# Own edges on the diagonal block of the adjacency, and means stored by partition, in a graph network block

## The chip, the core and the metric

The kernel runs on one core of a Trainium2 chip. The metric is the time of one execution on the device in microseconds (us), the median of several runs. Engines are named as in the profile: PE (TensorE, with PEld for its weight loads), DVE (VectorE), ACT (ScalarE), POOL (GpSimd) and SP (SyncE).

## The reference

3125 nodes have 128 features each, and 53125 edges, sorted by destination: 25000 random edges in both directions and one edge from each node to itself (its own edge). Two blocks follow one another, each with a residual and a layer norm.

```python
deg = segment_sum(ones, dst); deg_inv = where(deg > 0, 1 / max(deg, 1), 0)
mean_agg(h) = segment_sum(h[src], dst) * deg_inv
sage(h, Ws, Wn, b) = h @ Ws + mean_agg(h) @ Wn + b
x = layernorm(x + sage(relu(sage(x, W_self1, W_neigh1, b1)), W_self2, W_neigh2, b2))
# second block: per edge one of 3 relations, relation 1 scaled by (edge_weight + 1) / 2
out = segment_sum(x[src] @ W[type].T (scaled), dst) + x
x = layernorm(x + relu(batchnorm(out)))
```

## The kernel before

Nodes are cut into 25 tiles of 125. Edges are first brought into buckets: for each destination tile, one bucket for every source tile and one for the own edges (26 keys, the own key last), each of at most 128 edges. This sort stands at the front and isn't timed here part by part.

**The build of the adjacency and the first aggregate** (about 147 to 291 us). For each destination tile t, DVE writes one-hot matrices of source and destination places (`tile_hot`, L1050) in two halves, 14 keys and 12 keys. Each half has a single buffer, so it waits until PE has used that of tile t - 1 (`first_used` for the first half, `self_ready` for the second). PE (`build`, L1512) multiplies them into 25 blocks of 125 x 125 counts in PSUM (L1531), four to a bank, plus a column with the count of own edges (L1521). ACT copies the banks into `adj` (L690 is its copy helper) and the counts into `self_count` (L722). PE then multiplies the 25 blocks of tile t - 1 by the features, held as a high and a low half and a column of ones (`aggregate`, L1544, into one of two banks). The first tiles are written out on PE, and the others stand in a loop of two tiles a trip, in which `adj` is addressed by a register. On DVE, `mean` (L1072) of tile t - 2 stands behind the one-hots of tile t. It computes the inverse degree (L1077, L1080), copies it (L1082), multiplies it by the count of own edges (`self_inv`, L1083), scales the low half (L1084), adds the high half (L1087), and adds `self_inv` times the node's own features (L1092), after a wait for the store of the mean two tiles before.

SP stores each mean to DRAM (`store_mean`, L510), node by node. The whole set is loaded again in two parts (L520, tiles 0 to 13, and L526, tiles 14 to 24) into `means`. That memory is the one-hots' own: the first part waits for `first_used` of the last tile, the second for `self_ready`. SP's instructions run in order: the stores of the last three means stand behind the first load.

**The first convolution** (about 295 to 349 us), 25 tiles in a pipeline on PE written out in full (L1561): two transposes (L1567, L1568; the second reads `means`), four products into the hidden layer (L1575 to L1578), two products with `w2` (L1584, L1585). ACT copies and applies relu. DVE (`self_part`, L1114) adds the self term and the bias to `x_sb` (L1120, L1122), adds `self_inv` times the neighbour product g (L1124, since own edges aren't in `adj`), and splits g in two halves (L1125, L1128). The results overwrite `means` tile by tile. PSUM has five slots for this pipeline.

**The second convolution** (about 349 to 442 us): per tile 25 products of `adj` with the two halves of g (L1599), layer norm, transpose, product with the relation weights (L1610), and a store of the row to `y_table`.

**The dense stage** (about 442 to 768 us): destination tiles alternate. For even ones PE builds weighted blocks and uses them, key by key (`use`, L1643, products at L1653 to L1655; the own key, the last, reads `x1_self`, which ACT copies). For odd ones POOL gathers rows of `y_table` (L640, 18 indirect DMAs a tile) and PE sums them (L1677).

Of the kernel before, what the change touches and what calls it, by code (L numbers as in the profile page):

```python
# [24 lines left out]
F32 = mybir.dt.float32  # L25
# [27 lines left out]
def gnn_block(nc, x, edges, ew, w_self1, w_neigh1, b1, w_self2, w_neigh2, b2,  # L53
# [35 lines left out]
    with ExitStack() as ctx:  # L89
# [37 lines left out]
        means_dram = nc.dram_tensor("means_dram", (N, F), F32).ap()  # L127
# [21 lines left out]
        self_count = sb("self_count", [P, TILES])  # L149
        self_inv = sb("self_inv", [P, TILES])  # L150
# [63 lines left out]
        MEANS_FIRST = PLACES * 2 * SPLIT[0] // (2 * F)  # L214

# [10 lines left out]
        ones_r = sb("ones_r", [RANKS, 1], BF16)  # L226
# [98 lines left out]
        self_ready = sem("self_ready")  # L325
# [3 lines left out]
        mean_ready = sem("mean_ready")  # L329
        mean_stored = sems("mean_stored", 2)  # L330
        MEANS_IN = sems("MEANS_IN", 2)
# [149 lines left out]
        def _(sp):  # L481
# [17 lines left out]
            with sp.If(fits):  # L499
# [8 lines left out]
                mean_rows = means_dram.rearrange("(t p) f -> p t f", p=P)  # L508
# [17 lines left out]
                sp.dma_start(means[:, MEANS_FIRST:TILES, :], mean_rows[:, MEANS_FIRST:TILES, :]).then_inc(MEANS_IN[1], 16)  # L526
# [56 lines left out]
        def _(pool):  # L583
# [11 lines left out]
            nc.gpsimd.memset(ones_r[:], 1.0)  # L595
# [75 lines left out]
        def _(act):  # L671
# [16 lines left out]
            with act.If(fits):  # L688
# [26 lines left out]
                with act.Fori(0, TILES) as t:  # L715
# [161 lines left out]
        def _(dve):  # L877
# [58 lines left out]
            step(V.tensor_scalar(dst_n, src_hi, -1.0, float(TILES), ALU.mult, ALU.add))  # L936
            step(V.tensor_tensor(dst_n, dst_n, is_self, ALU.mult))
            step(V.tensor_tensor(dst_n, dst_n, src_hi, ALU.add))
            step(V.scalar_tensor_tensor(out=bucket_of, in0=dst_n, scalar=1.0, in1=is_in, op0=ALU.add, op1=ALU.mult))
# [66 lines left out]
            with dve.If(fits):  # L1006
# [65 lines left out]
                def mean(t, u, fresh=False):  # L1072

                    s = t * 4
# [21 lines left out]
                def both_hots(t):  # L1096

                    for h in range(2):
                        dve.wait_ge((first_used, self_ready)[h], t + 1)
                        tile_hot(t, h)  # L1100
# [695 lines left out]
```

## Time and profile before

| | us |
|---|---|
| median of 3 runs (lowest, highest) | 770.97 (770.58, 771.17) |
| the profiled execution, its own time | 769.71 |
| its span in the trace | 768.1 |
| PE busy, DVE busy in the span | 617.8, 595.8 |
| ACT busy, POOL busy in the span | 361.8, 274.5 |

In a timeline row the columns are start in us, duration in us, engine, line, operation, output <- input with shapes, and the count of merged instructions; in brackets is the engine's idle time before it and what ended it. A row of merged instructions is as long as from the first's start to the last's end.

### The profile page before, as it was taken

How to read it: one execution, taken by the hardware profiler on the slowest of the kernel's cores; microseconds unless marked ns; L12 is line 12 of the kernel's file. 1: busy time of each engine (PE TensorE's matmuls, PEld its weight loads, DVE VectorE, ACT ScalarE, POOL GpSimd, SP SyncE). 2: the span in 40 equal slices, each digit the busy share in tenths (PEclk: the TensorE clock that was granted, in tenths of full speed). 3: DMA queues.
4: the chain of work that ended last, by engine and by line, in shares of the span. 5: the costliest groups of instructions: out<-in, count | busy, mean ns of one | idle time of the engine just before them, and what ended most of it. 6: DMA issues, size and time to landing. Idle time of an engine off the chain costs nothing.

```text
span 768.1 us, 19324 instructions
## 1 busy us (share of the span) xinstructions
PE 617.8 (80%) x5755; PEld 561.7 (73%) x5755; DVE 595.8 (78%) x1346; ACT 361.8 (47%) x1268; POOL 274.5 (36%) x278
## 2 busy tenths in 40 slices
PE   0062266599888897998999899979998889988995
PEld 0030155598788887998898688979898889988985
DVE  4799899989999983665689849876887966887672
ACT  4100021365565653662333487636765566655752
POOL 2454000000000000000000058777777777777772
PEclk9996655589999999999999999989999999999999
DMA  3600100000000003000321111112111111111121
GB/s 98 68 5 4 37 0 0 36 8 13 10 10 13 10 27 86 3 1 2 100 96 53 60 55 39 47 55 59 45 54 54 52 54 48 54 54 54 44 56 38
DMA packets 36444, 30.79 MB, mean 40 GB/s; under 512 B 14223, under 2 KB 32450, under 8 KB 36402
## 3 DMA queue, kind: packets, MB, share of 16 engines
q0 software_dynamic: 7936, 14.66, 7.2%
q1 hardware_dynamic: 23714, 15.29, 7.0%
q10 hardware_dynamic: 4752, 0.33, 0.6%
q8 instruction: 21, 0.34, 0.2%
q14 instruction: 21, 0.17, 0.1%
HBM read 20.90 MB, written 9.36 MB: 39 GB/s over the span
## 4 chain that ended last, share of the span: by engine, by line
POOL 28%; PE 27%; issue 20%; DVE 17%; DMA 3%; ACT 2%; DVEq 1%; SPq 1%; PEldq 0%; POOLq 0%; ACTq 0%
POOL big L640 28%; PE ps L1599 9%; PE ps L1502 4%; DVE pairs L1050 2%; PE ps L1610 2%; DVE big L1022 2%; DMA pairs<-means_dram 1%; PE ps L1584 1%; PE ps L1585 1%; DVE big L960 1%; ACT big L677 1%; PE ps L1677 1%; DVE slots L1087 1%; DMA big<-in_edges 1%; PE ps L1544 1%
## 5 line engine op out<-in xcount | busy, mean ns | idle before, releaser
L690 ACT ACTIVATE big<-ps 125x125 f32<-125x125 f32 (+3 forms) x864 | 265.3, 374 | 116.3 <-PE ps L1531 57.7
L640 POOL DMA_INDIRECT big<-y_table,big x216 | 240.5, 1113 | 125.6 <-issue 125.6
L1655 PE MATMUL ps<-big,x_sb 125*128 125x125 f32 x650 | 125.3, 274 | 0.0
L586 POOL IOTA big<- 128x256 f16 (+4 forms) x6 | 4.7, 794 | 315.0 <-PE ps L1599 314.6
L1655 PEld LDWEIGHTS ps<-big,x_sb 125*128 125x128 f32 x650 | 97.5, 190 | 3.6
L1653 PE MATMUL ps<-big 125*128 125x250 f16 x338 | 91.6, 271 | 5.0 <-ACT big L690 5.0
L1639 PE MATMUL ps<-big 128*128 128x250 f16 x338 | 93.5, 280 | 0.7 <-ACT features L690 0.6
L1050 DVE TENSOR_TENSOR pairs<-slots 128x3584 bf16<-128x3584 f16 (+1 forms) x50 | 92.3, 1886 | 1.7 <-issue 1.6
L1654 PE MATMUL ps<-big 125*128 125x250 f16 x338 | 90.7, 268 | 0.0
L1544 PE MATMUL ps<-features,big 125*125 125x257 f16 x625 | 83.7, 291 | 0.0
L690 ACT ACTIVATE slots<-ps 128x125 f32<-128x125 f32 (+6 forms) x125 | 26.1, 246 | 117.9 <-PE ps L1502 107.8
L1544 PEld LDWEIGHTS ps<-features,big 125*125 (+1 forms) x625 | 77.8, 134 | 1.8 <-issue 0.2
L1599 PEld LDWEIGHTS ps<-pairs,big 125*125 (+1 forms) x625 | 71.0, 139 | 9.6 <-issue 3.9
L1599 PE MATMUL ps<-pairs,big 125*125 125x256 f16 x625 | 73.7, 276 | 2.6 <-DVE pairs L1128 2.6
L1640 PE MATMUL ps<-big 128*128 128x125 f16 x338 | 74.5, 220 | 0.0
L1641 PE MATMUL ps<-big 128*128 128x125 f16 x338 | 74.4, 220 | 0.0
L1677 PE MATMUL ps<-big 128*125 128x128 f32 x432 | 56.6, 294 | 17.3 <-DMA big<-y_table,big 17.3
L1677 PEld LDWEIGHTS ps<-big 128*125 128x125 f32 x432 | 54.7, 207 | 18.9 <-DMA big<-y_table,big 17.4
L1234 DVE TENSOR_SCALAR big<-big 128x125 f32<-128x125 f32 x216 | 67.1, 364 | 0.0
L1531 PE MATMUL ps<-pairs 128*128 128x125 bf16 x625 | 46.6, 226 | 16.8 <-DVE pairs L1050 12.7
L1502 PE MATMUL ps<-big 128*128 128x104 f16 (+1 forms) x450 | 34.1, 256 | 32.0 <-DVE big L1022 31.1
L1531 PEld LDWEIGHTS ps<-pairs 128*128 128x128 bf16 x625 | 38.4, 101 | 24.9 <-DVE pairs L1050 14.7
(223 smaller groups left out, 1054.7 us busy)
## 6 DMA issues: line engine op xcount, KB each, us to landing
y_table<-features SPq DMA_DIRECT2D x25, 187.5 KB
big<-y_table,big POOLq DMA_INDIRECT x216
x_sb<-in_x SPq DMA_DIRECT2D x1, 1562.5 KB
means_dram<-slots SPq DMA_DIRECT2D x25, 62.5 KB
out<-big SPq DMA_DIRECT2D x12, 125.0 KB
pairs<-means_dram SPq DMA_DIRECT2D x1, 875.0 KB
pairs<-means_dram SPq DMA_DIRECT2D x1, 687.5 KB
slots_dram<-slots SPq DMA_DIRECT2D x1, 650.0 KB, 3.2
```

The lines of the kernel that those rows point to most:

```text
L640: pool.indirect_dma_start(out=feat_t[:, u, j * F:(j + 1) * F], out_offset=None, in_=y_table, in_offset=bass.IndirectOffsetOnAxis(ap=idx_t[ ...
L690: copy = lambda o, a: nc.scalar.activation(o, a, ACT.Copy)
L1050: return V.tensor_tensor(both_hot[h].rearrange("p f (g n c) -> p (f g) n c", n=PLACES, c=2), every_place(place_iota, w), by_place(hot_plac ...
L1531: last = mm(ps[:, at:at + P], s_hot[:, b // 2, :, b % 2], d_hot[:, b // 2, 0:P, b % 2], start=True, stop=True)
L1544: last = mm(bank(6 + u, 0, 2 * F + 1)[0:P, :], adj[:, one(t), b * P:(b + 1) * P].rearrange("p a n -> p (a n)"), xhl[:, b, 0:2 * F + 1], st ...
L1599: last = mm(conv_bank(k, 0, 2 * F)[0:P, :], adj[:, one(t), b * P:(b + 1) * P].rearrange("p a n -> p (a n)"), ghl[:, b, :], start=(b == 0), ...
L1639: mm(ps[:, o:o + 2 * P], hot(0), pair, start=True, stop=True)
L1640: mm(ps[:, o + 2 * P:o + 3 * P], hot(0), hot(3)[:, 0:P], start=True, stop=False)
L1653: mm(ps[:, HIGH:HIGH + 2 * P], high, a02[:, at, :], start=first, stop=last)
L1654: mm(ps[:, LOWER:LOWER + 2 * P], lower_part, a02[:, at, :], start=first, stop=last)
L1655: mm(ps[:, FULL:FULL + P], x1_self[:, u, :] if last else x_sb[:, b, :], a1[:, at, :], start=first, stop=last).then_inc(block_used, 1)
L1677: last = mm(ps[0:P, GATHERED:GATHERED + F], dst_t[:, u, j * P:(j + 1) * P], feat_t[:, u, j * F:(j + 1) * F], start=(j == 0), stop=(j == J ...
```

## The change

Own edges get the first key. Their block is accumulated in PSUM onto the block of source tile t (the diagonal block of `adj`), so `adj`, the degree column and both aggregates contain them; the column of counts, `self_count` and `self_inv` go away. The mean is two operations after the inverse degree, and `self_part` has four operations instead of five. For tiles 13 to 24 the diagonal block belongs to the second half: PE starts the own block at the end of the first half and closes the sum as the first product of the second half. For tile 24, whose bank is shared with the first group, the own block comes last of all. PE's loop over the build is written out for all tiles, and `adj` is addressed there without a register. Means lie in DRAM by partition, and are loaded in three parts: tiles 0 to 3 and 4 to 13, one behind the other, and 14 to 24. In the dense stage the own key is used first.

```diff
-        means_dram = nc.dram_tensor("means_dram", (N, F), F32).ap()
+        means_dram = nc.dram_tensor("means_dram", (P, TILES * F), F32).ap()
...
+        MEANS_SHARES = (0, 4, MEANS_FIRST, TILES)
...
+                def load_means(n):
+                    tiles = slice(*MEANS_SHARES[n:n + 2])
+                    sp.dma_start(means[:, tiles, :], means_dram.rearrange("p (t f) -> p t f", f=F)[:, tiles, :]).then_inc(MEANS_IN[n], 16)
...
-                    sp.dma_start(means_dram[bass.ds(t * P, P), :], mean_out[:, u, :]).then_inc(mean_stored[u], 16)
+                    sp.dma_start(means_dram[:, bass.ds(t * F, F)], mean_out[:, u, :]).then_inc(mean_stored[u], 16)
...
-                sp.dma_start(means[:, 0:MEANS_FIRST, :], mean_rows[:, 0:MEANS_FIRST, :]).then_inc(MEANS_IN[0], 16)
+                load_means(0)
+                load_means(1)
                 for t in range(TILES - 3, TILES):
                     store_mean(t, t % 2)
-                sp.wait_ge(self_ready, TILES + 1)
+                sp.wait_ge(second_used, TILES + 1)
...
+                load_means(2)
...
-                    act.wait_ge(self_ready, t + 2)
-                    copy(adj[:, one(t), (TILES - 1) * P:TILES * P], ps[0:P, 0:P].rearrange("p (a f) -> p a f", a=1))
-                    copy(self_count[:, one(t)], ps[0:P, 4 * P:4 * P + 1]).then_inc(blocks_kept, 1)
+                    act.wait_ge(second_used, t + 2)
+                    act.wait_ge(first_used, t + 2)
+                    copy(adj[:, one(t), (TILES - 1) * P:TILES * P],
+                         ps[0:P, 0:P].rearrange("p (a f) -> p a f", a=1)).then_inc(blocks_kept, 1)
...
-                    V.tensor_scalar(rstd[:, u:u + 1], sums(2 * F, 2 * F + 1),
-                                    self_count[:, one(t)], 1.0, ALU.add, ALU.max).then_inc(conv_step, 1)
+                    V.tensor_scalar(rstd[:, u:u + 1], sums(2 * F, 2 * F + 1), 1.0, None, ALU.max).then_inc(degree_step, 1)
...
-                    V.tensor_tensor(self_inv[:, one(t)], self_count[:, one(t)], rstd[:, u:u + 1], ALU.mult)
...
-                    V.scalar_tensor_tensor(out=low[:, u, :], in0=sums(0, F), scalar=rstd[:, u:u + 1], in1=low[:, u, :],
-                                           op0=ALU.mult, op1=ALU.add).then_inc(conv_step, 1)
-                    dve.wait_ge(conv_step, s + 4)
+                    dve.wait_ge(conv_step, t + 1)
                     if not fresh:
                         dve.wait_ge(mean_stored[u], (t - u) * 8)
-                    V.scalar_tensor_tensor(out=mean_out[:, u, :], in0=x_sb[:, one(t), :].rearrange("p a f -> p (a f)"),
-                                           scalar=self_inv[:, one(t)], in1=low[:, u, :],
+                    V.scalar_tensor_tensor(out=mean_out[:, u, :], in0=sums(0, F), scalar=rstd[:, u:u + 1], in1=low[:, u, :],
                                            op0=ALU.mult, op1=ALU.add).then_inc(mean_ready, 1)
...
-                    V.scalar_tensor_tensor(out=xt, in0=g, scalar=self_inv[:, one(t)], in1=xt, op0=ALU.mult, op1=ALU.add)
...
+                        tiles = list(range(h * SPLIT[0] - h, h * SPLIT[0] + w - 1))
+                        late = t == TILES - 1
+                        if h == 1 and t in tiles and not late:
+                            tiles.remove(t)
+                            tiles.insert(0, t)
...
+                        for s in tiles:
+                            if s % 4 == 0 or (s == t and h == 1):
+                                wait_bank(s)
+                            if s == t and h == 0:
+                                block(t, 0, True, False)
+                            last = block(s, s + 1 - h * SPLIT[0], s != t or late, s != t or not late)
...
+                        if h == 0:
+                            if t > tiles[-1] and not late:
+                                wait_bank(t // 4 * 4)
+                                last = block(t, 0, True, False)
+                            if not late:
                                 last.then_inc(first_used, 1)
+                            first = block
+                        elif late:
+                            first(t, 0, False, True).then_inc(first_used, 1)
...
-                with pe.Fori(1, TILES // 2) as i:
-                    for u in range(2):
-                        build(i * 2 + (u + 1))
-                        aggregate(i * 2 + u, u)
+                for t in range(1, TILES):
+                    build(t)
+                    aggregate(t - 1, (t - 1) % 2)
...
-                    if last:
+                    if first:
                         high, lower_part = (x1hl[:, one(q * 2), c:c + F].rearrange("p a f -> p (a f)") for c in (0, F))
                         pe.wait_ge(self_copied, q + 1)
                     else:
-                        high, lower_part = (x1hl[:, b, c:c + F] for c in (0, F))
+                        high, lower_part = (x1hl[:, b - 1, c:c + F] for c in (0, F))
```

## Rows read from the trace of the kernel before

**Rows 1.** The page, the chain that ended last, shares of the span by engine.

```profile
POOL 28%; PE 27%; issue 20%; DVE 17%; DMA 3%; ACT 2%; DVEq 1%; SPq 1%; PEldq 0%; POOLq 0%; ACTq 0%
```

**Rows 2.** Windows: stretch, its length, engines' busy us, PE clock, DMA share, GB/s.

```profile
240.00:270.00 30.00, 26.89 (x272) 24.74 (x270) 27.33 (x48) 17.30 (x44) 0.00 (x0) 1.00 0.04 11
...
299.00:346.00 47.00, 47.00 (x331) 43.02 (x331) 31.28 (x116) 28.85 (x95) 0.00 (x0) 1.00 0.08 20
```

**Rows 3.** Timeline of the build, 205 to 219 us, DVE's instructions.

```profile
204.91 0.21 DVE L1077 TENSOR_SCALAR rstd<-ps,self_count 125x1 f32<-125x1 f32 x1
...
205.44 0.15 DVE L1082 COPY deg_inv<-rstd 125x1 f32 x1
205.55 0.16 DVE L1083 TENSOR_TENSOR self_inv<-self_count,rstd 125x1 f32 x1
205.62 0.34 DVE L1084 TENSOR_SCALAR slots<-ps,rstd 125x128 f32<-125x128 f32 x1
...
206.00 0.35 DVE L1087 SCALAR_TENSOR_TENSOR slots<-ps,rstd,slots 125x128 f32<-125x128 f32 x1
206.60 0.35 DVE L1092 SCALAR_TENSOR_TENSOR slots<-x_sb,self_inv,slots 125x128 f32<-125x128 f32 x1 [0.25 <-DVE slots L1087]
206.87 3.69 DVE L1050 TENSOR_TENSOR pairs<-slots 128x3584 bf16<-128x3584 f16 x2
...
210.47 0.21 DVE L1077 TENSOR_SCALAR rstd<-ps,self_count 125x1 f32<-125x1 f32 x1
...
212.60 3.69 DVE L1050 TENSOR_TENSOR pairs<-slots 128x3584 bf16<-128x3584 f16 x2 [0.17 <-issue]
```

**Rows 4.** The same timeline, PE's instructions.

```profile
209.39 0.98 PE L1531 MATMUL ps<-pairs 128*128 128x125 bf16 x14 [0.32 <-issue]
...
211.29 3.37 PE L1544 MATMUL ps<-features,big 125*125 125x257 f16 x25
```

**Rows 5.** Timeline from 264 to 310 us: the end of the build, the load, the first convolution.

```profile
283.36 0.29 SPq L520 DMA_DIRECT2D pairs<-means_dram  x1
...
283.87 0.81 PE L1531 MATMUL ps<-pairs 128*128 128x125 bf16 x11 [0.54 <-DVE pairs L1050]
...
287.91 2.76 PEld L1544 LDWEIGHTS ps<-features,big 125*125 125x125 bf16 x25 [0.20 <-issue]
...
294.94 0.44 PE L1567 MATMUL ps<-ident,x_sb 125*128 125x125 f32 x1 [4.03 <-DMA pairs<-means_dram]
...
299.25 0.60 PE L1584 MATMUL ps<-w,slots 128*125 128x256 f32 x2
```

**Rows 6.** Windows while the first part of the means loads, and after it.

```profile
287.90:291.00 3.10, 2.98 (x26) 2.76 (x25) 1.61 (x8) 0.00 (x0) 0.00 (x0) 1.00 0.38 95
296.00:297.00 1.00, 0.86 (x5) 0.86 (x5) 0.00 (x0) 0.47 (x2) 0.00 (x0) 0.50 0.13 33
```

**Rows 7.** The page's DMA issues: queue, count, size, us from issue to landing.

```profile
big<-slots_dram SPq DMA_DIRECT2D x1, 650.0 KB, 4.0
pairs<-means_dram SPq DMA_DIRECT2D x1, 875.0 KB
```

**Rows 8.** DMA queues from 299 to 346 us: packets, MB, share of 16 engines.

```profile
q8 instruction: 2, 0.03, 0.4%
```

**Rows 9.** Timeline from 338 to 362 us: the end of the first convolution.

```profile
346.70 0.35 DVE L1124 SCALAR_TENSOR_TENSOR x_sb<-ps,self_inv,x_sb 125x128 f32 x1
346.97 0.28 DVE L1125 TENSOR_TENSOR slots<-ps,pairs 125x128 f32<-125x128 f32 x1
...
349.35 10.07 PE L1599 MATMUL ps<-pairs,big 125*125 125x256 f16 x75 [2.56 <-DVE pairs L1128]
...
359.26 2.75 PEld L1599 LDWEIGHTS ps<-pairs,big 125*125 125x125 bf16 x25
```

**Rows 10.** Timelines of two steps of the dense stage, PE's sums of gathered rows.

```profile
606.97 4.23 PE L1677 MATMUL ps<-big 128*125 128x128 f32 x36 [2.13 <-DMA big<-y_table,big]
...
632.05 5.88 PE L1677 MATMUL ps<-big 128*125 128x128 f32 x36 [2.11 <-DMA big<-y_table,big]
```

More of the change, by code:

```diff
@@ L1512, in build, with wait_bank @@
                 def build(t):
+                    at = lambda s: s // 4 % (GROUPS - 1) * BANK + s % 4 * P
+                    def wait_bank(s):
+                        if s == TILES - 1:
+                            pe.wait_ge(blocks_kept, t * GROUPS + (GROUPS + 1))
+                        elif s // 4 == 0:
+                            pe.wait_ge(blocks_kept, t * GROUPS + GROUPS)
+                        else:
+                            pe.wait_ge(blocks_kept, t * GROUPS + (s // 4 + 1))
                     for h, w in enumerate(SPLIT):
@@ new lines, in block @@
+                        def block(s, b, start, stop, s_hot=s_hot, d_hot=d_hot):
+                            return mm(ps[:, at(s):at(s) + P], s_hot[:, b // 2, :, b % 2], d_hot[:, b // 2, 0:P, b % 2],
+                                      start=start, stop=stop, skip_group_check=(s == t))
+                        tiles = list(range(h * SPLIT[0] - h, h * SPLIT[0] + w - 1))
[3 more added lines that the diff above has]
+                            tiles.insert(0, t)
@@ new lines, in build @@
+                        group_ends = {g: [s for s in tiles if s // 4 == g][-1] for g in range(GROUPS - 1)
+                                      if 4 * g + 3 in tiles}
+                        for s in tiles:
[4 more added lines that the diff above has]
+                            last = block(s, s + 1 - h * SPLIT[0], s != t or late, s != t or not late)
+                            if s == group_ends.get(s // 4):
+                                last.then_inc(blocks_ready, 1)
+                            if s == tiles[-1] and h == 1:
+                                last.then_inc(second_used, 1)
@@ L1536, in build @@
+                        if h == 0:
[3 more added lines that the diff above has]
+                            if not late:
                                 last.then_inc(first_used, 1)
-                def aggregate(t, u, fresh=False):
+                            first = block
+                        elif late:
+                            first(t, 0, False, True).then_inc(first_used, 1)
@@ L1540, in aggregate @@
+                def aggregate(t, u):
                     pe.wait_ge(blocks_kept, t * GROUPS + 2 * GROUPS)
-                    if not fresh:
+                    if t > 1:
                         pe.wait_ge(mean_ready, t - 1)
                     for b in range(TILES):
-                        last = mm(bank(6 + u, 0, 2 * F + 1)[0:P, :],
-                                  adj[:, one(t), b * P:(b + 1) * P].rearrange("p a n -> p (a n)"),
+                        last = mm(bank(6 + u, 0, 2 * F + 1)[0:P, :], adj[:, t, b * P:(b + 1) * P],
@@ L1550, in _ @@
                 build(0)
-                for t in (1, 2):
+                for t in range(1, TILES):
                     build(t)
-                    aggregate(t - 1, (t - 1) % 2, fresh=True)
-                with pe.Fori(1, TILES // 2) as i:
-                    for u in range(2):
-                        build(i * 2 + (u + 1))
-                        aggregate(i * 2 + u, u)
+                    aggregate(t - 1, (t - 1) % 2)
                 aggregate(TILES - 1, 0)
@@ L1565, in _ @@
                         pe.wait_ge(bank_free, t + 1)
-                        pe.wait_ge(MEANS_IN[int(t >= MEANS_FIRST)], 16)
+                        pe.wait_ge(MEANS_IN[sum(t >= first for first in MEANS_SHARES[1:3])], 16)
                         nc.tensor.transpose(conv_bank(k, 0, P), x_sb[:, t, :], ident[0:P, 0:P])
```

57 lines of the change are left out of this document (14 added, 43 removed).

## The prediction, made before the changed kernel was run

> **What bounds the kernel now.** I read the chain that ended last first [rows 1]: POOL, PE, "issue" and DVE share it, so no engine bounds the whole and each stage has to be read alone. The windows by stage come second [rows 2]: while the adjacency is built (240 to 270 us) VectorE is busy 27.33 us of 30 and PE 26.89, both nearly full; in the first convolution (299 to 346 us) PE is busy 47.00 of 47. Busy shares can't say which of two full engines sets the pace of the build, so the third view is the order of VectorE's instructions over two tiles [rows 3]. The two one-hot operations of a tile start at 206.87 and the mean behind them at 210.47, which is 3.60 us for 3.69 us of work: they never wait. The mean runs from its first operation to the next one-hots in 1.96 us (204.91 to 206.87) and in 2.13 us in the other half of the loop (210.47 to 212.60). So a tile costs 5.56 and 5.73 us, 5.65 on average, all of it VectorE working, issuing, or waiting for itself. PE in the same stretch needs 0.98 us for 14 blocks, so about 0.8 for the other 12, and 3.37 for the aggregate [rows 4]: some 5.2 us, with small waits for VectorE's one-hots between. VectorE is the bound of this stage, PE is 0.45 us behind it.
>
> Two places are idle behind the build. PE issues nothing from about 291 to 294.94 while the first load of the means lands: SP could issue it only at 283.36, when the one-hots whose memory it takes were used, and it needed 11.45 us [rows 5]. Then PE runs at a granted clock of 0.50, which is 1.2 GHz [rows 6], and takes 4.31 us from its first transpose to the first product with `w2` (299.25) [rows 5]. At the end of the first convolution PE waits 2.56 us for VectorE's last two tiles, and the 75 matmuls behind the wait take 10.07 us where the weight loads of 25 take 2.75 later on [rows 9]. The dense stage from 440 us on ends in the gathers: PE waits for their data (2.13 and 2.11 us in two of the steps [rows 10]), and POOL has 28% of the chain [rows 1].
>
> **Part A, the mean in two operations.** Per tile VectorE loses `self_inv` and the third operation, and the wait for the stored mean moves ahead of the second. From [rows 3], half one: `self_inv` starts 0.11 us after the copy of the inverse degree, and the next operation 0.07 after that; without it I take 0.11 from the copy to the low part, so 0.07 goes. From the low part to the high part it is 0.38 us, from the high part to the third operation 0.60, because the wait for the store and its register work stand there. Now the low part is followed by that wait and the final operation: between 0.38 (wait free) and 0.60 (all of it exposed). I take 0.46, since what went into 0.60 also includes fetching an address by register that the new operation no longer needs. Gain: 0.07 + 0.38 + 0.60 - 0.46 = 0.59 us. In half two the sum to the next one-hots is 2.13 instead of 1.96 but the third operation starts about 0.1 earlier, so I take 0.45 to 0.5 there. Average 0.52, bounds 0.40 and 0.60. Means 0 to 21 stand between one-hots, 22 of them; the last three come when no one-hot follows. 22 x 0.52 = **11.4 us** (8.8 to 13.2). The period falls to about 5.13 us.
>
> This holds only if PE follows. Its loop becomes straight code: an aggregate with fixed addresses takes 2.76 us (25 weight loads [rows 5]) where the loop's takes 3.37, so PE needs 0.98 + 0.8 + 2.8 + one own block of 0.07, some 4.65 us. It stays ahead by 0.5 us. The own block of tiles 13 to 24 waits for a bank that ACT emptied one tile earlier; behind it on PE only the second half of the build is queued, whose one-hots come later still. ACT loses one small copy per tile, which it did while waiting for PE: nothing.
>
> **Part B, the hand-over.** Call the start of the last half build T (283.87 [rows 5]). For the last tile the own block is closed last, so the memory of the first one-hots is released at about T + 0.9 instead of T - 0.5: the load starts 1.4 us later. Two loads are queued one behind the other, 250 and 625 KB, and the store of mean 22 comes behind both on SP. The rate: the old load moved 896,000 bytes in 11.45 us, 95 GB/s once it flowed, on 0.38 of the DMA engines [rows 6]; a load of 650 KB in long rows over 128 partitions took 4.0 us [rows 7]. The new rows are longer but still on 125 partitions, so I keep the old rate, the slow bound, with 2 us ahead of the first byte (11.45 less 896,000 bytes at 95 GB/s): the first part lands at T + 0.9 + 2.0 + 2.7 = T + 5.6. At the rate of the 650 KB load it would land some 2 us earlier, which PE could not use, and the deduction below would go. The Trainium skill ("DMA: Bandwidth & Descriptors", section "Why a DMA increments its semaphore by 16 and not by 1") says that a transfer uses the largest number of engines up to 16 that divides its slowest dimension, which is 5 for 125: that speaks against a faster load by the new layout, and the trace agrees roughly, with 0.38 of 16 engines busy [rows 6]; by it the sum stays as I make it.
>
> PE meanwhile does the last two aggregates, now both in straight code: T + 0.75 + 2 x 2.8 = T + 6.4. The load is there 0.8 us earlier, so PE goes on without a pause. Before, its first transpose was at T + 11.07: 4.65 us gained. Without the pause the clock has no reason to fall. The start-up then takes about 2.95 us instead of 4.31: the stretch is four transposes, two waits for ACT that don't shrink, and eight matmuls that halve. 1.35 us (0 to 1.6). Next in line is the second part, landed at T + 12.4 at the old rate; its first tile is wanted some one and a half tiles behind the start-up, at 2 us a tile (47 us for some 24 tiles [rows 2]): T + 6.4 + 2.95 + 2.9 = T + 12.2. The last mean waits for the store behind both parts, and VectorE starts its share of the convolution 1 to 2 us late. PSUM has five slots for that. I deduct 0.3 (0 to 0.7). The third part is wanted only 14 tiles later. B gives 4.65 + 1.35 - 0.3 = **5.7 us** (3.9 to 6.3).
>
> **Part C, the end of the first convolution.** VectorE's last two tiles lose the third of five operations, worth the 0.27 us to the next start or its full 0.35 [rows 9]: 2 x 0.3 = **0.6 us** (0.5 to 0.7). In the other 23 tiles PE is the bound and this is hidden.
>
> **Part D, the clock behind that wait.** PE's pause there shrinks from 2.56 to about 1.95 us. Pauses of 2.13 and 2.11 us in the dense stage went both ways: 36 matmuls took 4.23 us after the one and 5.88 after the other [rows 10]. After a shorter one I expect full speed: 10.07 - 3 x 2.75 = **1.8 us**, or 0.
>
> **Own key first, in the dense stage**: the same 26 products, one address by register now in the first. ACT makes the own copy before it keeps the first block, so the moved wait is met. Nothing; PE waits 2 us per step for the gathers, which would cover it. Without that cover it costs at most what a wait with a register address costs VectorE, 0.60 - 0.38 = 0.22 us [rows 3], 2.9 us in 13 steps.
>
> **Sum.** 11.4 + 5.7 + 0.6 + 1.8 = 19.5 us, against the profiled execution's 769.71 us (a span of 768.1 and 1.6 around it): 750.2. The median of the runs, 770.97, is 1.26 above that execution, so **751.5 us**.
>
> **Rivals.** *The clock falls all the same* at the second convolution: 753.3. The pauses of [rows 10] speak for it, their mix against it. *PE becomes the bound of the build*: if fixed addresses don't shorten the aggregate between the builds, PE needs 5.25 us and some waiting, period 5.4, part A is 22 x 0.25 = 5.5, and it comes out at 757.4. Against it stands the 2.76 us row [rows 5]. *The first part of the means lands late*, when SP's loads and store share the queue and the transfer takes twice my 4.7 us: PE idles 4 us again, and the slow clock returns: B falls to about 0.5, 756.7. Against it, the 4.0 us of [rows 7]. *Slower*: straight code for 20 tiles has to be fetched. In the first convolution 331 + 331 instructions of PE came with two instruction packets [rows 2, 8], so 20 x 51 x 2 = 2040 new instructions need about six. PE has 0.5 us of slack per tile, 1.6 per packet. If each fetch stalled PE for more than 1.6 + 19.5/6 = 4.9 us, all would be lost; at 8 us, twice the 4.0 us of the 650 KB load, it is 6 x 6.4 = 38 us on top of 751.5, 790. Against it: PE's 47.00 of 47 in that same stretch. *It does not do what it says*: if VectorE's chain were not the pace, A would be 0 and the rest give 762.9; the unbroken one-hots speak against it.
>
> **Numbers.** Forecast 0.50, clock 0.26, PE 0.09, late load 0.07, no pace 0.02: all faster. About 0.2% (1.5 us) is what a measurement of this kernel can tell from no change; 0.02 for a result inside it, slower 0.04. With all bounds good it is 749.0 (13.2 + 6.3 + 0.7 + 1.8); with all bad and no gain of the clock 757.8 (8.8 + 3.9 + 0.5). This range holds the first four cases.
>
> **What would show it.** Right: VectorE's period near 5.13 us with the mean's operations five to a tile; aggregates of 2.8 us and PE waiting some 0.5 us for one-hots; the first transpose right behind the last aggregate at clock 1.00; a pause of about 1.95 us ahead of the second convolution; the dense stage as long as before. Wrong: PE unbroken in the build with VectorE idle, a PE pause behind "issue" at regular distances, or a pause for the means.

## The result and the profile after

The changed kernel takes **746.68 us** (median of 4 runs, 745.37 to 748.67) where the kernel before took 770.78 beside it. The ratio is 0.9717, with a 95% interval of 0.9697 to 0.9738. It is faster, as forecast, but by 24.1 us where I forecast 19.5, and the time lies 2.3 us below the lower end of the range. The profiled executions, on which the stages below are read, took 745.37 us (a span of 743.8) and before it 769.71 (768.1): 24.3 us apart.

To see where these 24.3 us came from I cut both spans at the same eight instructions, and read their start times off the timelines:

| stage, from ... to the next | before | after | gain | forecast |
|---|---|---|---|---|
| front and sort, to the first one-hots of the build | 147.18 | 147.76 | -0.58 | 0 |
| first one-hots, to the first operation of the first mean | 13.29 | 12.53 | 0.76 | 0 |
| build: to the last half build (T) | 123.40 | 108.95 | **14.45** | 11.4 (A) |
| hand-over: to the first transpose | 11.07 | 6.36 | 4.71 | 4.65 (B) |
| start-up: to the first product with `w2` | 4.31 | 3.03 | 1.28 | 1.35 (B) |
| first convolution: to the start of the second | 50.10 | 49.11 | 0.99 | 0.6 - 0.3 (C, B) |
| second convolution: to the first gather | 99.20 | 97.61 | 1.59 | 1.8 (D) |
| dense stage, to the end | 319.55 | 318.45 | 1.10 | 0 |

The gains add up to 24.3. Every change landed in the stage where it was expected, and the build holds most of the difference to the forecast: 3.05 us. The dense stage ran for 315.3 to 322.3 us in the kernels below, each of which has the dense code of one of the two, so its 1.10 can't be read as an effect. The 0.76 us at the head of the build can't be read as an effect either: there PE's clock rises from half to full (the window 154 to 156 us is at 0.50 in both kernels, 160 to 162 at 1.00), and the first aggregate took 3.78 us before, 3.00 after, and 3.26 to 4.54 in six kernels below that have the changed kernel's code up to there, where the stage itself took 12.79 to 13.61 us.

The chain that ended last, from the page of the changed kernel, to be held against [rows 1]:

```profile
PE 30%; POOL 26%; issue 19%; DVE 18%; DMA 2%; ACT 2%; SPq 1%; DVEq 1%; PEldq 0%; POOLq 0%; ACTq 0%
```

The window of the build, changed kernel (stretch, its length, busy us of PE, PEld, DVE, ACT, POOL, PE clock, DMA share, GB/s), against [rows 2]:

```profile
240.00:270.00 30.00, 27.10 (x315) 26.01 (x313) 28.22 (x45) 19.38 (x44) 0.00 (x0) 1.00 0.05 14
```

VectorE is at 28.22 of 30 us and is still the fuller engine. The timeline of the build, VectorE's instructions of two tiles, against [rows 3]:

```profile
204.56 0.15 DVE L1078 TENSOR_SCALAR rstd<-ps 125x1 f32<-125x1 f32 x1
...
205.04 0.16 DVE L1082 COPY deg_inv<-rstd 125x1 f32 x1
205.12 0.34 DVE L1083 TENSOR_SCALAR slots<-ps,rstd 125x128 f32<-125x128 f32 x1
205.49 0.35 DVE L1087 SCALAR_TENSOR_TENSOR slots<-ps,rstd,slots 125x128 f32<-125x128 f32 x1
206.01 3.69 DVE L1052 TENSOR_TENSOR pairs<-slots 128x3584 bf16<-128x3584 f16 x2 [0.16 <-issue]
209.62 0.15 DVE L1078 TENSOR_SCALAR rstd<-ps 125x1 f32<-125x1 f32 x1
...
210.18 0.34 DVE L1083 TENSOR_SCALAR slots<-ps,rstd 125x128 f32<-125x128 f32 x1
210.65 0.35 DVE L1087 SCALAR_TENSOR_TENSOR slots<-ps,rstd,slots 125x128 f32<-125x128 f32 x1
210.92 3.68 DVE L1052 TENSOR_TENSOR pairs<-slots 128x3584 bf16<-128x3584 f16 x2
```

From the first operation of the mean to the next one-hots it is now 1.30 us in half one of the loop (209.62 to 210.92; before 1.96) and 1.45 in half two (204.56 to 206.01; before 2.13). The half is told by the "issue" ahead of the one-hots, which stands at the loop's end in both kernels. So a tile gains 0.66 and 0.68 us, and the average period falls from 5.65 to 4.98. PE's instructions in the same timeline, against [rows 4]:

```profile
208.20 0.97 PE L1520 MATMUL ps<-pairs 128*128 128x125 bf16 x14
209.76 0.85 PE L1520 MATMUL ps<-pairs 128*128 128x125 bf16 x12 [0.59 <-DVE pairs L1052]
210.45 2.96 PE L1556 MATMUL ps<-features,big 125*125 125x257 f16 x25
```

PE still waits for VectorE's one-hots, 0.59 us in this tile and 0.43 in the tile before. The hand-over, from a timeline of all engines in the changed kernel, against [rows 5]:

```profile
269.24 0.93 PE L1520 MATMUL ps<-pairs 128*128 128x125 bf16 x13 [0.40 <-DVE pairs L1052]
...
270.20 0.66 SPq L509 DMA_DIRECT2D pairs<-means_dram  x2
...
275.60 0.27 PE L1574 MATMUL ps<-ident,x_sb 125*128 125x125 f32 x1
...
278.63 0.60 PE L1591 MATMUL ps<-w,slots 128*125 128x256 f32 x2
...
280.51 0.35 DVE L1087 SCALAR_TENSOR_TENSOR slots<-ps,rstd,slots 125x128 f32<-125x128 f32 x1 [3.90 <-DMA means_dram<-slots]
```

The first transpose starts with no idle time ahead of it. The last mean waits 3.90 us for a store that is queued behind the two loads. The start of the second convolution, from PE's timeline, and the window behind it (columns as above), against [rows 9]:

```profile
327.74 8.40 PE L1606 MATMUL ps<-pairs,big 125*125 125x256 f16 x75 [1.57 <-DVE pairs L1119]
```

```profile
328.00:334.00 6.00, 6.00 (x57) 6.00 (x56) 1.99 (x7) 0.29 (x1) 0.00 (x0) 1.00 0.01 3
```

The pause is 1.57 us where it was 2.56, the 75 products take 8.40 where they took 10.07, and the clock is at 1.00, which is 2.4 GHz.

### The profile page after: what moved, and what is told of

Its sections match the earlier page's. It is cut to its first block, busy times and chain, and to the rows that moved or that the text cites. A ratio compares the mean times of both kernels' runs of the same rounds, so it can differ in the third digit from the quotient of the medians.

```text
span 743.8 us, 18311 instructions
## 1 busy us (share of the span) xinstructions
PE 601.3 (81%) x5755; PEld 550.5 (74%) x5755; DVE 573.4 (77%) x1271; ACT 360.7 (48%) x1243; POOL 272.9 (37%) x277
## 4 chain that ended last, share of the span: by engine, by line
PE 30%; POOL 26%; issue 19%; DVE 18%; DMA 2%; ACT 2%; SPq 1%; DVEq 1%; PEldq 0%; POOLq 0%; ACTq 0%
POOL big L641 26%; PE ps L1606 9%; PE ps L1493 4%; DVE pairs L1052 4%; PE ps L1617 2%; PE ps L1684 2%; DVE big L1024 2%; PE ps L1662 2%; PE ps L1591 1%; PE ps L1592 1%; DVE big L962 1%; PE ps L1556 1%; ACT big L678 1%; DMA big<-in_edges 1%; DVE big L963 1%
## 5 line engine op out<-in xcount | busy, mean ns | idle before, releaser
L1606 PEld LDWEIGHTS ps<-pairs,big 125*125 (+1 forms) x625 | 69.4, 136 | 8.6 <-issue 3.9
L1556 PE MATMUL ps<-features,big 125*125 125x257 f16 x625 | 73.8, 273 | 0.0
L1606 PE MATMUL ps<-pairs,big 125*125 125x256 f16 x625 | 72.0, 273 | 1.6 <-DVE pairs L1119 1.6
L1556 PEld LDWEIGHTS ps<-features,big 125*125 125x125 bf16 x625 | 69.3, 136 | 0.0
L1493 PEld LDWEIGHTS ps<-big 128*128 128x128 f16 x450 | 29.6, 131 | 36.4 <-issue 17.8
```

The source lines that it names most:

```text
L1493: last = mm(bank(k, 0, halves * 2 * KEYS), hot[:, j // 2, :, j % 2], fields[:, j // 2, :, :, j % 2], start=(j == 0), stop=(j == J - 1))
L1556: last = mm(bank(6 + u, 0, 2 * F + 1)[0:P, :], adj[:, t, b * P:(b + 1) * P], xhl[:, b, 0:2 * F + 1], start=(b == 0), stop=(b == TILES - 1))
L1606: last = mm(conv_bank(k, 0, 2 * F)[0:P, :], adj[:, one(t), b * P:(b + 1) * P].rearrange("p a n -> p (a n)"), ghl[:, b, :], start=(b == 0), ...
```

## The experiments

The kernels form three groups. In a group all are compared with the same runs of the kernel before: 768.7 us (14 runs) in the first, 767.39 (7 runs) in the second, 768.01 (13 runs) in the third. Stages are those of the table above.

### Group 1: what is a tile of the build worth, and to which part

**PE's straight code alone**, in the kernel before.

```diff
-                with pe.Fori(1, TILES // 2) as i:
-                    for u in range(2):
-                        build(i * 2 + (u + 1))
-                        aggregate(i * 2 + u, u)
+                for t in range(2, TILES - 1):
+                    build(t + 1)
+                    aggregate(t, t % 2)
```

> The kernel before with one edit: PE's loop over the build is written out for all tiles, nothing else. The build gained 14.4 us from the first mean to the last half build, 3 us more than part A's 11.4. Theory 1 (VectorE's mean sets the pace, and its operations were priced too low): PE's aggregates fall from 3.37 to about 2.95 us each, PE waits longer for one-hots, the period of a tile stays 5.65 us, the time stays within 1 us of the kernel before. Rival (the straight code gave part of the gain): the period falls by 0.13 us or more, the time by 3 us or more.

Measured: 768.34 us, ratio 0.9991 (0.9977 to 1.0005), no change; the build takes 123.44 us. Its PE timeline, an aggregate and the blocks behind it:

```profile
206.34 2.99 PE L1544 MATMUL ps<-features,big 125*125 125x257 f16 x25
209.55 0.98 PE L1531 MATMUL ps<-pairs 128*128 128x125 bf16 x14 [0.22 <-DVE pairs L1050]
```

The aggregate falls from 3.37 [rows 4] to 2.99 us, and PE now waits for VectorE's one-hots (0.22 us here). From 165 to 265 us the row of instruction fetches reads, in this kernel as in the changed one:

```profile
q8 instruction: 8, 0.13, 0.5%
```

It is 8 packets where the kernel before has 1, and from 165 to 265 us no pause of PE stands behind "issue" in these two. So the fetches come, about as many as I counted, and no cost of them shows.

**The changed kernel with all three removed things back in the mean**: `self_count` and `self_inv` are zeros, and the operations, operands and waits are those of before. The next two put back only the operand of the degree, and only the third operation.

```diff
-  V.tensor_scalar(rstd[:, u:u + 1], sums(2 * F, 2 * F + 1), 1.0, None, ALU.max).then_inc(degree_step, 1)
+  V.tensor_scalar(rstd[:, u:u + 1], sums(2 * F, 2 * F + 1), self_count[:, one(t)], 1.0, ALU.add, ALU.max).then_inc(degree_step, 1)
...
+  V.tensor_tensor(self_inv[:, one(t)], self_count[:, one(t)], rstd[:, u:u + 1], ALU.mult)
...
-  dve.wait_ge(conv_step, t + 1)
+  dve.wait_ge(conv_step, t * 2 + 1)
+  V.scalar_tensor_tensor(out=low[:, u, :], in0=sums(0, F), ...).then_inc(conv_step, 1)
+  dve.wait_ge(conv_step, t * 2 + 2)
...
-  V.scalar_tensor_tensor(out=mean_out[:, u, :], in0=sums(0, F), scalar=rstd[:, u:u + 1], in1=low[:, u, :],
+  V.scalar_tensor_tensor(out=mean_out[:, u, :], in0=x_sb[:, one(t), :].rearrange("p a f -> p (a f)"),
+                         scalar=self_inv[:, one(t)], in1=low[:, u, :],
```

> The changed kernel with the old mean of VectorE: the degree reads a count per node (here zeros), self_inv is made, and the third operation adds self_inv times the features (zero). Everything else of the change stays. Theory 1: the period returns to 5.65 us, the time rises by 22 x 0.66 = 14.5 us to about 761. Rival (3 us came from PE's straight code): the period becomes 5.5 us, the time rises by 11 us to about 757.5.

Measured: 764.29 us, ratio 0.9941 (0.9911 to 0.9971); the build takes 123.50 us, 14.55 more than in the changed kernel and 0.10 more than in the kernel before. Hand-over, start-up and both convolutions are those of the changed kernel to 0.1 us; the dense stage ran for 321.63 us, inside the spread above. The whole gain of the build is VectorE's mean, and nothing else in the change moves it.

> The changed kernel, where only the degree operation reads a count per node again (zeros), as a second operand with an add. My sum gave this no price. Theory 1: its 0.15 us becomes 0.21, the period rises by 0.07 us, 22 x 0.07 = 1.5 us in the build. Rival (the operand is free, the shorter time came from elsewhere): the period stays 4.98 us.

Measured: 749.43 us, ratio 0.9731 (0.9703 to 0.976); the build takes 109.97 us, 1.02 more than in the changed kernel, 0.046 a tile. The operation itself goes from 0.15 to 0.21 us; part of that is hidden in the next steps of the chain.

> The changed kernel, where only the third operation of the mean is back (it adds zero times the features), with the wait for the store before it. Theory 1: the period rises by about 0.49 us to 5.47, 22 x 0.49 = 10.8 us in the build. If I priced the wait right in the prediction (0.46 us between the low part and the last operation), the third operation is worth 0.52 and the period rises to 5.5; if the wait is quite hidden in one half and shows in the other, as the trace suggests (0.37 and 0.47), the third operation is worth 0.51 and 0.48.

Measured: 758.97 us, ratio 0.9862 (0.9821 to 0.9903); the build takes 120.31 us, 11.36 more, **0.516 a tile**. What is left for `self_inv`, by subtraction, is 14.55 - 11.36 - 1.02 = 2.17 us, 0.10 a tile. VectorE's timeline of this kernel, half two of the loop:

```profile
210.16 0.35 DVE L1089 SCALAR_TENSOR_TENSOR slots<-ps,rstd,slots 125x128 f32<-125x128 f32 x1
210.68 0.35 DVE L1094 SCALAR_TENSOR_TENSOR slots<-x_sb,self_inv,slots 125x128 f32<-125x128 f32 x1 [0.17 <-DVE slots L1089]
211.20 3.69 DVE L1056 TENSOR_TENSOR pairs<-slots 128x3584 bf16<-128x3584 f16 x2 [0.17 <-issue]
```

The high part comes 0.38 us behind the low part (at 209.78), the third operation 0.52 later, the one-hots 0.52 later. In the changed kernel's half two the final operation comes 0.37 us behind the low part and the one-hots 0.52 behind it. So the wait for the stored mean costs nothing in that half, and the whole step of 0.52 is gone.

### Group 2: which part of the hand-over, and the end of the first convolution

Three kernels take the layout and the split of the loads apart, starting from the changed kernel.

```diff
-        means_dram = nc.dram_tensor("means_dram", (P, TILES * F), F32).ap()
+        means_dram = nc.dram_tensor("means_dram", (N, F), F32).ap()
...
-        MEANS_SHARES = (0, 4, MEANS_FIRST, TILES)
+        MEANS_SHARES = (0, MEANS_FIRST, TILES)
```

The first edit, with the store and load that belong to it, is the old layout, the second is two loads. Both together:

> The changed kernel with the old storing and loading of the means: by node in DRAM, in two parts (tiles 0 to 13, and 14 to 24). Theory of part B: the first part lands 11.45 us after its issue at T + 0.96, so the first transpose comes at T + 12.4 instead of T + 6.36, the clock falls in the pause and the start-up takes 4.3 us instead of 3.03: 7.3 us in all, some 754. Rival (the hand-over gained by the shorter aggregates and not by the load): under 2 us.

The old layout with three loads:

> The changed kernel with three loads, but the means stored by node in DRAM (pieces of 512 bytes). Theory of part B: the three parts alone make the gain, since the first part lands at T + 5.7 also at the old 95 GB/s, and the second at T + 12.4 against a need at T + 12.2: the time stays within 0.5 us of the changed kernel. Rival (the layout made the gain): the first part lands after T + 6.36 and PE pauses, 3 us or more.

The new layout with two loads:

> The changed kernel with the means stored by partition (rows of 7 KB), but loaded in two parts again. Theory of part B: on 125 partitions the longer rows help little; the changed trace shows some 120 to 130 GB/s instead of 95, so 896,000 bytes land about 2 + 7.2 us after T + 0.96, the first transpose comes at T + 10.2, the clock falls, together about 5 us more than the changed kernel. Rival (long rows bring the 650 KB load's rate): it lands at about T + 6, nothing is lost.

Measured: 755.28 us, ratio 0.9824 (0.9778 to 0.987) with both; 747.64, 0.9717 (0.9672 to 0.9761) with the old layout; 752.90, 0.9785 (0.9741 to 0.9829) with two loads. The first transposes, from PE's timelines of the three in this order:

```profile
282.61 0.44 PE L1573 MATMUL ps<-ident,x_sb 125*128 125x125 f32 x1 [5.95 <-DMA pairs<-means_dram]
```

```profile
276.48 0.27 PE L1574 MATMUL ps<-ident,x_sb 125*128 125x125 f32 x1
```

```profile
280.76 0.44 PE L1573 MATMUL ps<-ident,x_sb 125*128 125x125 f32 x1 [4.01 <-DMA pairs<-means_dram]
```

The hand-over takes 12.47, 6.35 and 10.52 us, and the start-up 5.20, 3.03 and 5.19. Without the split PE idles and its transposes run at half clock again (0.44 us for 0.27). With the split nothing is idle ahead of the first transpose in either layout. Where the load counts, as in the first and the third, the layout is worth 1.95 us. With the split it is worth little: in the old layout PE waits once more, for the second part of the load, at the fifth tile.

```profile
282.68 0.30 PE L1574 MATMUL ps<-ident,x_sb 125*128 125x125 f32 x1 [0.17 <-DMA pairs<-means_dram]
```

That is 12.55 us behind T (270.13 in this kernel), and 3.17 us behind the first product with `w2` where the changed kernel takes 2.84. The first convolution takes 49.46 us for 49.11. Windows of SP's load, old layout with two loads, then new layout with two:

```profile
277.00:279.00 2.00, 0.00 (x0) 0.00 (x0) 0.47 (x3) 0.00 (x0) 0.00 (x0) 0.99 0.38 95
```

```profile
273.00:275.00 2.00, 2.00 (x20) 2.00 (x19) 0.90 (x5) 0.00 (x0) 0.00 (x0) 1.00 0.34 134
...
277.00:279.00 2.00, 0.00 (x0) 0.00 (x0) 0.56 (x3) 0.00 (x0) 0.00 (x0) 1.00 0.32 93
```

The new layout moves 134 GB/s at first and 93 later, with fewer DMA engines busy (0.34 and 0.32 for 0.38). From 273 to 275 us the old layout with two loads moves 103. The Trainium skill ("DMA: Bandwidth & Descriptors", section "Why a DMA increments its semaphore by 16 and not by 1") lets a transfer use the largest number of engines, up to 16, that divides its slowest dimension, which for 125 partitions is 5 of 16, or an estimated share of 0.31. The shares of both layouts, 0.32 to 0.38, are near that. That section doesn't tell the rate, in which the layouts differ.

**The fifth operation back in `self_part`**, with zeros, in the changed kernel:

```diff
-  dve.wait_ge(self_step, t + 1)
-  V.tensor_tensor(xt, xt, b2r[:], ALU.add)
+  dve.wait_ge(self_step, t * 2 + 1)
+  V.tensor_tensor(xt, xt, b2r[:], ALU.add).then_inc(self_step, 1)
+  dve.wait_ge(self_step, t * 2 + 2)
+  V.scalar_tensor_tensor(out=xt, in0=g, scalar=self_count[:, one(t)], in1=xt, op0=ALU.mult, op1=ALU.add)
```

> The changed kernel with VectorE's fifth operation back in its part of the first convolution (it adds zero times the product). Theory of parts C and D: PE's pause ahead of the second convolution returns from 1.57 to about 2.5 us, the convolution is 1.0 us longer, and the clock falls behind the pause (75 matmuls in 10.1 instead of 8.4 us): 2.6 us in all. Rival (the clock behind the pause goes by chance and not by its length): the convolution is 1.0 longer, the matmuls still take 8.4 us.

Measured: 750.98 us, ratio 0.9767 (0.9722 to 0.9813). The first convolution takes 50.12 us (49.11 in the changed kernel, 50.10 before), the second 99.21 (97.61, 99.20). VectorE's timeline of the last tile but one shows the price; the first fence is the changed kernel, the second has the operation back:

```profile
325.64 0.29 DVE L1115 TENSOR_TENSOR x_sb<-x_sb,b2r 125x128 f32 x1
325.85 0.28 DVE L1116 TENSOR_TENSOR slots<-ps,pairs 125x128 f32<-125x128 f32 x1
```

```profile
325.86 0.29 DVE L1118 TENSOR_TENSOR x_sb<-x_sb,b2r 125x128 f32 x1
326.29 0.35 DVE L1120 SCALAR_TENSOR_TENSOR x_sb<-ps,self_count,x_sb 125x128 f32 x1
326.56 0.28 DVE L1121 TENSOR_TENSOR slots<-ps,pairs 125x128 f32<-125x128 f32 x1
```

From the bias to the subtraction it is 0.70 us with the operation and 0.21 without: the operation has to wait for the bias (0.43 from start to start), the subtraction doesn't. That is 0.49 a tile, and VectorE's last two tiles run unbroken: 2 x 0.49 = 0.98. The pause and the clock behind it come back too; PE's timeline and a window of this kernel:

```profile
328.94 10.03 PE L1611 MATMUL ps<-pairs,big 125*125 125x256 f16 x75 [2.59 <-DVE pairs L1124]
```

```profile
329.00:334.00 5.00, 5.00 (x31) 5.00 (x32) 0.35 (x1) 0.00 (x0) 0.00 (x0) 0.67 0.01 3
```

### Group 3: the clock alone, and VectorE's loop

**The pause filled, in the kernel before**: work for PE that nobody waits for.

```diff
+                for _ in range(11):
+                    nc.tensor.transpose(ps[:, 0:128], ident[:], ident[:])
                 pe.wait_ge(g_pairs, TILES)
```

> The kernel before with 11 more transposes of the identity on PE, between the last product of the first convolution and the wait for VectorE's last two tiles (their results are overwritten). They fill the first 0.8 to 1.5 us of the 2.56 us pause, and nothing waits for them. Theory: the 75 products behind the pause ran at half clock because PE was idle for too long; idle for only some 1.1 to 1.8 us, the clock stays at 1.00, and the stretch from the second convolution's start to the first gather falls from 99.2 to 97.6 us, with the end of the first convolution unmoved (50.1 us). That is 1.6 us of the time. Rival: the clock falls for another reason than the idle time (the work's own kind, or a moment); then the stretch stays at 99.2 us.

Measured: 767.64 us, ratio 0.9993 (0.9972 to 1.0015). PE's timeline and the window behind the pause:

```profile
348.12 1.36 PE L1593 MATMUL ps<-ident 128*128 128x128 f32 x11
350.85 8.40 PE L1601 MATMUL ps<-pairs,big 125*125 125x256 f16 x75 [1.36 <-DVE pairs L1128]
```

```profile
349.00:359.00 10.00, 8.64 (x80) 8.40 (x79) 4.80 (x18) 1.70 (x3) 0.00 (x0) 1.00 0.00 0
```

With 1.36 us of idle time the clock stays at 1.00, the 75 products take 8.40 us, and the stage falls from 99.20 to 97.89: PE's idle time is what lowered the clock here. The time itself doesn't confirm it, since 1.3 us is within the interval. In the profiled execution the gain was lost earlier: the clock came back later at the start of the first convolution, so that the start-up took 5.19 us for 4.31, as in two kernels of group 2, and the rest of that convolution 50.78 for 50.10. The filling itself delayed nothing: from the start of the last two products with `w2t` to the second convolution it is 3.49 us, and 3.48 in the kernel before.

**VectorE's loop over the build written out**, first in the changed kernel, then in the kernel before (with no other edit):

```diff
-                with dve.Fori(2, TILES // 2) as i:
-                    for u in range(2):
-                        both_hots(i * 2 + u)
-                        mean(i * 2 + (u - 2), u)
+                for t in range(4, TILES - 1):
+                    both_hots(t)
+                    mean(t - 2, t % 2)
```

> The changed kernel with VectorE's loop over the build (two tiles a trip) written out as well, so that tile indices and the count awaited for the store of the mean are constants. Theory: VectorE's chain sets the pace, and part of what it does not spend on operations (0.16 us behind the final operation in one half of the loop, 0.47 instead of 0.37 us between its last two operations in the other) is register work of the loop. The period falls from 4.98 us to 4.80 to 4.90, the build from 108.95 to between 106 and 107.4 us, the time by 1.5 to 3 us. Rival 1: these gaps belong to the semaphores and not to registers; build 108.95, no change, as for PE's straight code. Rival 2: PE, which has 0.59 us of waiting per two halves, becomes the pace at once; then the build falls by less than 1 us and PE stops waiting for one-hots.

> The kernel before with VectorE's loop over the build written out and nothing else. Its halves took 1.96 and 2.13 us from the first operation of the mean to the next one-hots. If the 0.17 us between the halves, and the 0.25 us by which the third operation (behind the wait for the store) cost more than the second, are register work, both halves come to 1.8 to 1.9 us, and the build falls from 123.4 to 119 to 121 us. If they are the semaphore's, nothing changes. The gain of the mean in two operations that I forecast too small (0.52 us a tile, measured 0.66) contained this work: if it falls here by more than 0.1 us a tile, that is where the rest was.

Measured: **741.57 us**, ratio 0.9654 (0.9619 to 0.9688), in the changed kernel, where the build takes 103.55 us; 760.48, 0.9896 (0.9859 to 0.9933), in the kernel before, where it takes 115.01. Both fell by more than I expected: 5.40 and 8.39 us, which over the loop's 20 tiles is 0.27 and 0.42 a tile. VectorE's timelines, the changed kernel with the loop written out, then the kernel before with the loop written out:

```profile
203.33 0.15 DVE L1078 TENSOR_SCALAR rstd<-ps 125x1 f32<-125x1 f32 x1
...
204.16 0.35 DVE L1087 SCALAR_TENSOR_TENSOR slots<-ps,rstd,slots 125x128 f32<-125x128 f32 x1
204.43 3.68 DVE L1052 TENSOR_TENSOR pairs<-slots 128x3584 bf16<-128x3584 f16 x2
```

```profile
207.54 0.21 DVE L1077 TENSOR_SCALAR rstd<-ps,self_count 125x1 f32<-125x1 f32 x1
...
208.05 0.15 DVE L1083 TENSOR_TENSOR self_inv<-self_count,rstd 125x1 f32<-125x1 f32 x1
208.12 0.34 DVE L1084 TENSOR_SCALAR slots<-ps,rstd 125x128 f32<-125x128 f32 x1
208.50 0.35 DVE L1087 SCALAR_TENSOR_TENSOR slots<-ps,rstd,slots 125x128 f32<-125x128 f32 x1
208.88 0.35 DVE L1092 SCALAR_TENSOR_TENSOR slots<-x_sb,self_inv,slots 125x128 f32<-125x128 f32 x1
209.15 3.68 DVE L1050 TENSOR_TENSOR pairs<-slots 128x3584 bf16<-128x3584 f16 x2
```

With constants the mean takes 1.10 and 1.61 us from its first operation to the one-hots, the same for every tile: 0.06 of the difference is the operand of the degree, 0.07 `self_inv`, 0.38 the third operation. In the loop, the same edit is worth 0.67. The rest, 0.16 us a tile, is there only in the loop and went with the operations removed. Most of it stood ahead of the third operation, which starts 0.60 us behind the second in half one of the loop [rows 3], 0.51 in half two, and 0.38 with constants. Which part of the loop it is (the tile's address in a register, or the awaited count) isn't shown. Half two in the kernel before:

```profile
211.56 0.35 DVE L1087 SCALAR_TENSOR_TENSOR slots<-ps,rstd,slots 125x128 f32<-125x128 f32 x1
212.07 0.35 DVE L1092 SCALAR_TENSOR_TENSOR slots<-x_sb,self_inv,slots 125x128 f32<-125x128 f32 x1 [0.15 <-DVE slots L1087]
```

The kernel before has this form in its own trace, in the tiles that are written out in front of and behind the loop. Its timeline at tile 0, then at tile 22:

```profile
160.47 0.22 DVE L1077 TENSOR_SCALAR rstd<-ps,self_count 125x1 f32<-125x1 f32 x1 [1.31 <-PE ps L1544]
...
161.83 0.35 DVE L1092 SCALAR_TENSOR_TENSOR slots<-x_sb,self_inv,slots 125x128 f32<-125x128 f32 x1
162.10 3.69 DVE L1050 TENSOR_TENSOR pairs<-slots 128x3584 bf16<-128x3584 f16 x2
```

```profile
283.73 0.21 DVE L1077 TENSOR_SCALAR rstd<-ps,self_count 125x1 f32<-125x1 f32 x1
...
285.08 0.35 DVE L1092 SCALAR_TENSOR_TENSOR slots<-x_sb,self_inv,slots 125x128 f32<-125x128 f32 x1
```

Tile 0 takes 1.63 us, where the loop takes 1.96 and 2.13 [rows 3]. It has no wait for a stored mean; tile 22 has it, and is at its third operation after 1.35 us, as tile 0 is after 1.36 (the loop 1.69 and 1.60). The prediction drew on the loop's rows alone. The changed kernel with VectorE's loop written out is the fastest of all; PE's wait for the one-hots is down to some 0.24 us a tile in it.

## Why the prediction was right and wrong

**The step that failed is Part A**, the size of "22 x 0.52". The mechanism held: VectorE's chain was the pace, PE followed (it still waits for one-hots), and the kernel with the operations put back lost the whole gain of the build. But a tile gained 0.66 and 0.68 us, not 0.59 and 0.45 to 0.5. In half one I gave the operand of the degree nothing (its operation is 0.06 shorter, the build 0.046 a tile) and `self_inv` 0.07 (0.11); the final operation came 0.47 us behind the low part where I took 0.46. In half two I let the moved wait cost something, by reasoning from half one, though the rows gave both: it cost nothing (0.37), and the third operation went with its full step of 0.51. 22 x 0.67 is 14.7, against 14.45 measured. My upper bound for the average, 0.60, was half one's own estimate, while the free wait that I had named as one end (0.38 for 0.46) gives 0.67 there; so the lower end of the range, built on that bound, was too high. With 0.67 in place of 0.52 the sum would have been 22.8 us and the time 748.2. Most of the 1.5 us that are left to the 24.3 lies in the three stages that I put at nothing (-0.58, 0.76 and 1.10), where executions of the same code differ by about as much.

Of the 0.67 a tile, 0.16 is there only in the loop: with VectorE's loop written out in both kernels, the same edit takes the build from 115.01 to 103.55 us, which is 11.46 or 0.52 a tile. That this equals my 11.4 is chance, for I had priced the loop's rows and left out part of what stands in them.

**PE's slack and the fetches**: right. PE needs some 4.5 us a tile and waits 0.59 and 0.43. The rival by which PE becomes the bound, and the one by which straight code stalls, both fell with the first experiment. That PE's loop form would have held the changed kernel back is argued from its 3.37 us aggregate and not shown; it wasn't tried.

**Part B**: right. 4.71 + 1.28 = 6.0 us against 5.7, the first transpose at T + 6.36 against T + 6.4. The deduction of 0.3 did not come: the last mean did wait for its store, 3.90 us, but with the fifth operation back the first convolution takes the 50.10 us of before to 0.02, so nothing else moved in it. It does come at the old rate: with three loads in the old layout the second part holds PE up at T + 12.55, where I had it land at T + 12.4, and the first convolution is 0.35 us longer. So the split of the load makes the gain up to the first transpose alone, and the new layout saves the deduction. The rate was wrong, 95 GB/s where the first windows show 134; PE could not use the difference for the first part, and the deduction went, as the prediction said for a faster load. The 11.45 us given there for the old load stand in no row; from its issue to the transpose that waits for it, it is 11.58 (283.36 to 294.94 [rows 5]), which moves the landing by 0.1 us.

**Part C**: 0.99 us against 0.6. I counted the removed operation's own length or the time to its successor, and forgot the wait for its predecessor, 0.49 a tile in all.

**Part D**: right, 1.59 us against 1.8. The pause came out at 1.57 us instead of 1.95, since Part C was larger, and the clock stayed. Both directions were tried: the operation back in brings 2.59 us and the fall, PE kept busy in the kernel before takes both away.

**The own key first**: nothing in the time, as costed, but not for the reason that I gave. The wait for ACT ahead of PE's first products of a dense step is 0.46 to 0.49 us in the ten steps of the loop, where it was 0.36 to 0.39 in the kernel before, so the moved step is not free where it now stands. From the start of a slow sum of gathered rows (36 products in 5.88 us, not 4.23) to the output products in the middle of the step the timelines read 11.43 us before and 11.55 after. From there to the next sum, where PE waits for no gather, they read 13.03 and 13.11 before, and 12.97 and 12.98 after: the end of the step gives back about as much. The other order of keys wasn't run by itself in the changed kernel, and the spread of the stage hides half a microsecond.

## What to carry to other kernels

The price of an operation in a dependent chain is the time from its predecessor's start to its successor's, less what these two take without it; its own length is only a part, and small operations and extra operands on the same chain count too. Where a loop addresses its tiles by register, look in the same trace for tiles written out ahead of or behind the loop: their rows show what the loop itself costs, which here was 0.42 us a tile, against the 0.67 that the change removed. When both halves of an unrolled loop have rows, price each from its own.

## What was unexpected of the hardware

- The second operand of a one-column operation, with the addition it needs, costs VectorE 0.06 us (0.21 for 0.15; 0.046 a tile of the build), nearly as much as a whole further operation that waits for nothing (`self_inv`, 0.07 written out).
- The loop cost VectorE 0.27 to 0.42 us a tile, with seven to nine operations in each. Written out, its code showed no price of its own.
- Means by partition load at 134 GB/s at first where means by node load at 103, and both at some 95 later (93 and 95), with a smaller share of DMA engines busy (0.34 and 0.32 for 0.36 and 0.38).
- Ahead of the second convolution the clock fell behind every pause of 2.56 and 2.59 us (four kernels, the 75 products in 10.03 to 10.07 us) and behind none of 1.36 to 1.58 (nine kernels, 8.40). How long it stayed down differed from execution to execution: at the first convolution's start-up 4.31 us in one and 5.19 in another, with the same code.
